# One more block of embeddings turned on VectorE, and GpSimd's gathers reordered, in a three-layer interaction network

## The diff under test

Block 4 joins the blocks that VectorE turns: GpSimd splits it (`split_turned(4)`), VectorE turns it after unit 11's product of layer 1, and its three reads into `back`, two casts and two subtractions go. For blocks 5 to 7 the first cast (`high`) moves from slot (first - 3, 3), where it stands ahead of the previous block's take of x1, to (first - 2, 0), behind it; the second (`mid`) moves one slot. GpSimd's order is written out anew: block 5's gathers have no wait for a cast before them, block 6 has five of its gathers ahead of `split_rest(5)` where it had four, block 7 six ahead of `split_rest(6)`, and the folds stand elsewhere. On the queue of SyncE block 2's store stands ahead of the rows of units 7 and 9, where it stood between them.

```diff
-STORE_BEFORE = {3: 1, 8: 2}
+STORE_BEFORE = {3: 1, 7: 2}
...
-TURNED = 4
+TURNED = 5
...
         if s >= TURNED:
-            put(first - 3, 3, "high", s)
-            put(first - 2, 1, "mid", s)
+            put(first - 2, 0, "high", s)
+            put(first - 2, 2, "mid", s)
...
-TURN_AT = {4: 2, 7: 3}
+TURN_AT = {4: 2, 7: 3, 11: 4}
...
             fold_z12(0)
             after(1, 7, 4, 2, 5)
             after(1, 8, 4, 5, 8)
+            after(1, 9, 5, 0, 2)
+            split_turned(4)
             fold_z12(1)
-            after(1, 9, 5, 0, 3)
-            split_rest(4)
-            after(1, 10, 5, 3, 4)
-            split_low(4)
-            after(1, 11, 5, 4, 6)
+            after(1, 10, 5, 2, 5)
             fold_z3(0)
-            after(1, 12, 5, 6, 8)
-            for s in (6, 7):
-                n = 4 * s - 11
-                after(1, n, s, 0, 2)
-                fold_z12(s - 4)
-                after(1, n + 1, s, 2, 4)
-                split_rest(s - 1)
-                gather(s, 4, 5)
-                split_low(s - 1)
-                after(1, n + 2, s, 5, 6)
-                fold_z3(s - 5)
-                after(1, n + 3, s, 6, 8)
+            after(1, 12, 5, 5, 8)
+            after(1, 13, 6, 0, 2)
+            fold_z12(2)
+            gather(6, 2, 5)
+            split_rest(5)
+            after(1, 15, 6, 5, 6)
+            split_low(5)
+            gather(6, 6, 8)
+            fold_z3(1)
+            after(1, 17, 7, 0, 3)
+            fold_z12(3)
+            after(1, 18, 7, 3, 6)
+            split_rest(6)
+            gather(7, 6, 7)
+            split_low(6)
+            gather(7, 7, 8)
+            fold_z3(2)
             fold_z12(4)
             split_rest(7)
             split_low(7)
```

## The program it belongs to

```python
e = jnp.stack([tbl_f[ids[:, f]] for f in range(32)], axis=1)   # x0: (2048, 32, 16)
xk, outs = e, []
for W in (W0, W1, W2):                                        # W0 (32, 32, 64), W1 and W2 (32, 64, 64)
    xk = relu(einsum('bmd,bhd,mhk->bkd', e, xk, W))
    outs.append(sum(xk, axis=2))
z = concatenate(outs, axis=1)                                 # (2048, 192)
h = concatenate([z, dense_ctx], axis=1)
h = maximum(h @ W_top1 + b_top1, 0)
h = maximum(h @ W_top2 + b_top2, 0)
y = h @ W_top3
```

## The kernel as it stood

| | |
|---|---|
| time, median of 3 runs | 236.26 us (230.71 to 236.36) |
| the profiled execution | 231.42 us, span 229.6 us on its slowest core |
| span of the other cores | 220.4 to 228.9 us |
| mean granted TensorE clock | 0.940 to 0.961 of full speed |
| busy TensorE | 178.7 us, 78% |
| busy VectorE | 158.9 us, 69% |
| busy GpSimd | 103.9 us, 45% |
| busy ScalarE | 99.8 us, 43% |
| chain that ended last | DMA 32%, TensorE 31%, GpSimd 13%, VectorE 7%, ScalarE 6% |

### Profiler output for the unedited kernel

One profiled execution on the slowest core, in us unless ns is written; L12 is line 12 of the kernel. 1 busy time (PEld: TensorE's weight loads), 2 busy tenths in 40 slices (PEclk: granted clock), 3 DMA queues, 4 the chain that ended last, 5 costly groups with the idle time before them and its releaser, 6 DMA issues.

```text
span 229.6 us, 2838 instructions; the slowest of 8 cores (220.4 to 229.6 us)
## 1 busy us (share of the span) xinstructions
PE 178.7 (78%) x1050; PEld 82.6 (36%) x1050; DVE 158.9 (69%) x94; ACT 99.8 (43%) x198; POOL 103.9 (45%) x145
## 2 busy tenths in 40 slices
PE   0106559877999796999069982999739999999995
PEld 0103223533645332433023421333214334753574
DVE  0445499249998997697093975569385999984920
ACT  2003537742486638660357608364155633212212
POOL 3774446356774617880287506620060501400840
PEclk9999997999999999999859997799958999999999
DMA  5948399719244374948267390299507780000000
GB/s 122 300 101 187 36 192 208 145 12 190 20 105 86 90 149 113 204 71 177 45 189 159 43 217 7 47 223 212 116 0 184 184 183 3 0 0 0 3 0 0
DMA packets 15168, 24.80 MB, mean 108 GB/s; under 512 B 10274, under 2 KB 11572, under 8 KB 12724
## 3 DMA queue, kind: packets, MB, share of 16 engines
q10 hardware_dynamic: 2242, 14.70, 27.7%
q1 hardware_dynamic: 10866, 9.41, 19.6%
q0 software_dynamic: 2048, 0.53, 3.1%
HBM read 24.10 MB, written 0.53 MB: 107 GB/s over the span
## 4 chain that ended last, share of the span: by engine, by line
DMA 32%; PE 31%; POOL 13%; issue 8%; DVE 7%; ACT 6%; SPq 2%; ACTq 1%; DVEq 0%
PE accs L882 17%; DMA emb<-in_table,idx 14%; DMA back<-x_rows 12%; POOL emb L383 8%; DMA x_rows<-emb 5%; PE acc L842 4%; PE accs L878 3%; ACT quad L537 3%; DVE prod L748 3%; PE quad L814 2%; DVE x L703 2%; POOL x L412 2%; PE quad L894 2%; POOL x L420 2%; SPq L340 2%
## 5 line engine op out<-in xcount | busy, mean ns | idle before, releaser
L882 PE MATMUL accs<-prod,w2s 128*64 128x512 f32 x224 | 113.6, 613 | 1.1 <-DVE prod L748 1.1
L882 PE MATMUL accs<-prod,w1s 128*64 128x512 f32 x224 | 113.8, 613 | 0.1
L748 DVE TENSOR_TENSOR prod<-kept,quad 128x2048 f32<-128x2048 f32 x31 | 71.0, 2295 | 21.4 <-ACT quad L537 17.2
L748 DVE TENSOR_TENSOR prod<-kept,xp 128x2048 f32<-128x2048 f32 x29 | 66.4, 2290 | 16.3 <-ACT xp L561 14.2
L383 POOL DMA_INDIRECT emb<-in_table,idx x64 | 61.3, 957 | 31.5 <-issue 15.2
L814 PE MATMUL quad<-x,select 128*64 128x512 bf16 x186 | 42.4, 423 | 36.9 <-ACT kept L526 19.4
L882 PEld LDWEIGHTS accs<-prod,w1s 128*64 128x64 f32 x224 | 31.3, 142 | 35.5 <-issue 27.7
L517 ACT ACTIVATE sq<-quad 128x512 f32<-128x512 f32 x40 | 23.7, 598 | 42.6 <-PE quad L814 40.3
L526 ACT COPY kept<-quad 128x512 f32<-128x512 f32 x52 | 29.7, 587 | 23.1 <-PE quad L814 20.2
L814 PEld LDWEIGHTS quad<-x,select 128*64 128x64 bf16 x186 | 13.0, 118 | 68.0 <-issue 35.2
L882 PEld LDWEIGHTS accs<-prod,w2s 128*64 128x64 f32 x224 | 31.4, 142 | 6.9 <-issue 2.8
(11 more groups left out here) (65 smaller groups left out, 109.0 us busy)
## 6 DMA issues: line engine op xcount, KB each, us to landing
kept<-x_rows ACTq DMA_DIRECT2D x26, 512.0 KB, 6.3
kept<-x_rows SPq DMA_DIRECT2D x10, 512.0 KB
top<-in_top ACTq DMA_DIRECT2D x1, 1026.0 KB, 5.5
emb<-in_table,idx POOLq DMA_INDIRECT x64
back<-x_rows SPq DMA_DIRECT2D x12, 64.0 KB, 6.3
select<-in_select SPq DMA_DIRECT2D x1, 544.0 KB
all_in<-in_w_all SPq DMA_DIRECT2D x1, 512.0 KB, 4.8
w1s<-in_w SPq DMA_DIRECT2D x1, 512.0 KB
```

What stands on the lines that cost most here:

```text
L748: nc.vector.tensor_tensor(products_of(layer, q), kept[:, q % KEPT, :, :], x.unsqueeze(1).to_broadcast([128, GT, BLK]), ALU.mult).then_inc( ...
L882: last = mm(accs[64 * (layer - 1):64 * layer, s % 2, :], wk[layer][:, t, :], made, start=t == 0, stop=t == 15)
```

## Timing with the edit

Faster: a run takes 6.8% less time than it did.

The changed kernel takes 215.62 us (median of 10 runs, 212.74 to 230.04); the kernel before took 234.45 us in the 10 runs beside them. Two of the ten runs, at 228.82 and 230.04 us, had cores of one die at granted clocks of 0.82 to 0.89; every ratio and mean span here is of fast runs alone, without these two. The ratio is 0.932, with a 95% interval of 0.9227 to 0.9413. The profiled execution took 215.99 us, with a span of 213.6 us on its slowest core, 206.6 to 211.7 us on the others and a mean granted clock of 0.967 to 0.976.

What follows compares the result with a forecast made beforehand. The prediction took a loop of gather, store, read back and cast, no engine, as the limit from block 4 on. 108 + 45 + 63.5 = 216.5 us, with 1.8 us between span and time, gave about 218 us, range 211 to 226.

Steps and rivals of the forecast that it cites:

- The loop: From block 4 on, gather, store, read-back and cast bound the kernel; ScalarE's first cast waits 25.7 us in four waits.
- Block 5's read at about 108 us: Block 5's gathers wait for no cast, so its read ends at about 108 us, where it ended at 112.45.
- way to no gain: Row loads crowd block 5's read to 112 us again, TensorE stalls, block 4's turn adds 2.34 us: about 234 us.
- Two blocks in not much less than 45 us: From block 5's read to block 7's, 52.9 us fall to 45, floored by TensorE's 22.3 busy us a block.
- From block 7's read to the end, 63.5 us: From block 7's read to the span's end, 64.2 us become 63.5, as x1 is already through.
- The casts behind x1: In blocks 5 to 7, x1 no longer stands behind the first cast; VectorE had stood idle 17.2 us for x1.
- Block 2's gathers landing sooner: With unit 7's rows out of their way, block 2's gathers may gain 0 to 3 us, lost again in TensorE's order.

## Looking back

### Why the direction and the time came out as predicted, and which terms were wrong

The main cause is GpSimd's new order for the gathers of blocks 6 and 7. In the kernel before, that order alone gave a ratio of 0.9453 (0.9349 to 0.9556) of the 0.932 of the whole change; when it was taken out of the changed kernel, the ratio rose to 0.9712 (0.9519 to 0.9905), and with the casts' places taken out as well to 0.9922 (0.9766 to 1.0078).

- **The loop: right.** The prediction said that no engine is the limit in the middle of the kernel, but a loop of gather, store, read back, cast and subtraction, in which a late read makes the next one late. In the profile before, the first casts of blocks 5, 6 and 7 stood 25.5 and 27.4 us apart on the slowest core, each behind a wait for its read (TensorE's emptiest slices lie at 109 to 115, 138 to 143 and 166 to 172 us, the last two a few us later than the prediction read them); after the change they stand 20.0 and 18.7 us apart, and the last two wait for nothing. On all eight cores the way from block 5's cast to block 7's went from 46.4 to 55.9 us to 38.6 to 39.9 us. ScalarE's later work did not start past a cast that waited 9.67 us, nor GpSimd's past its subtraction, which waited 12.24 us. The Trainium skill, PSUM — Partial Sum Buffer, section Engine vs sequencer instructions, says that the queues of ScalarE, VectorE and GpSimd are strictly first in, first out; this trace agrees.
- **Block 5's read at about 108 us instead of 112.45 us: wrong.** It ended at 113.49 us on the slowest core; over eight cores the cast behind it starts at 109.0 us on average, where it started at 109.9 us. The gathers did come free of the casts' waits: block 5's last one left at 92.31 us, where it had left at 95.98 us, although GpSimd stood 4.8 us for VectorE's product of unit 12 (at 87.26 us, before at 87.72 us). The transfers behind the gathers took the gain back; the prediction's sum had nothing for that, only its way to no gain. On average over the cores the last gather left 4.2 us earlier, but from there to the issue of the reads it took 8.3 us instead of 7.0, and from the issue to the cast 10.0 us instead of 8.1. A part of the second is a load of 1,026 KB of the last layers' weights, which the cast's later place lets out ahead of the cast: with that load moved out of the read's way this took 8.4 us. In that run the reads were issued later, so the cast still came at 109.2 us on average; why the gathers take longer to land stays open. So the way to no gain that the prediction named, block 5's read as late as before because other loads crowd it, came true in that first half. The time fell all the same, since the reads of blocks 6 and 7 no longer came late behind it.
- **Two blocks in not much less than 45 us: wrong the other way.** They took 152.26 - 113.52 = 38.7 us. The floor was TensorE's whole busy time divided by eight blocks, 22.3 us a block. That was wrong twice. The whole busy time also holds the work at the start and the end: the two blocks' 114 and 106 instructions were busy 21.5 and 20.2 us before, 20.9 us a block. And this was inflated by the clock: they ran at a granted clock of 0.87, and took 18.98 and 18.22 us at 1.00. A busy time that was taken while an engine stood and started again is no floor.
- **From block 7's read to the end, 63.5 us: mis-sized.** Counted from block 7's first cast, which no longer waits for its read, it measured 61.3 us, because the product with x2 follows the cast sooner: 161.00 - 152.26 = 8.7 us, where there were 11.6. The cast now stands behind the take of x1 (1.46 and 0.77 us on ScalarE), which stood between the two. The two larger errors, block 5's read 5.5 us too early and the two blocks 6.3 us too long, nearly cancelled; that 218 us came so near to the 215.62 measured is in good part luck.
- **The casts behind x1: right in kind, second in worth.** (VectorE multiplies by x1 in layer 1 and by x2 in layer 2.) x1 no longer waits for a read. With the casts put back alone the kernel took 218.08 us, ratio 0.9359 (0.9244 to 0.9474), an interval that overlaps that of the whole change. With the casts in their new place but GpSimd's order put back, the waits came back as waits for x2, 26.2 us in three.
- **Block 2's gathers landing sooner: right, and lost again, but elsewhere.** The prediction had the gain lost in TensorE's order. The last gather took 5.69 us where it had taken 8.24 us, and block 2 was turned at 46.86 us instead of 49.57 us; block 3 was turned at 62.04 us instead of 62.76 us, after a wait of 1.9 us for its own parts, whose last gather took 6.01 us to land.

By the slowest core the intervals overlap, and the rest of the gain can't be split. The mean span of the eight cores scatters less from run to run, and splits it:

| kernel | mean span of the eight cores |
|---|---|
| the changed kernel | 208.4 to 209.6 us |
| the same, the weight load moved | 208.4 and 208.9 us |
| the casts put back | 212.7 to 213.4 us |
| GpSimd's order for blocks 6 and 7 put back | 218.1 and 219.0 us |
| both put back | 221.1 to 223.4 us |
| the kernel before, on the chip of the four above | 224.4 to 226.3 us |
| GpSimd's order alone in the kernel before, on another chip | 212.7 to 214.6 us |
| the kernel before, on that chip | 222.2 to 224.0 us |

GpSimd's order is worth 9 to 10 us wherever the casts stand, the casts' place some 4 us whichever the order, and the turn of block 4, block 5's gathers and block 2's store some 3 us together. These three are not separated from one another. Nor are the parts of GpSimd's order: the gathers set ahead of the subtractions, the folds set behind the gathers, and the waits for VectorE's products that fell away.

### What to carry to other kernels

Where a block's load is prepared by an engine that also waits for the previous block's load, count what that engine still has to do between the wait and the next block's last load; here that way lost 3.5 us for block 6 and 4.8 us for block 7, and with that order alone the way from block 5's cast to block 7's fell from 50.0 to 41.7 us on average over the cores. Work that doesn't depend on the wait goes ahead of it, and work that nobody is waiting for, such as the folds, goes behind what feeds the loop. Moving the waiting instruction past one consumer hands much of the wait to the next; here it was worth some 4 us, against 9 to 10 us for the order that took the wait away. It can also let a large load out ahead of the transfer that it waits for. A lower bound for a busy engine should be taken from a stretch in which it didn't stand still, and from the work of that stretch alone.

### What the runs showed of the hardware

Standing still cost TensorE twice. After the 8.53 us hole behind block 5's read its matmuls ran slower for some microseconds; the timeline of TensorE in the changed kernel (start us, us, engine, line):

```profile
114.80 0.64 PE L817 MATMUL quad<-x,select 128*64 128x512 bf16 x2 [8.53 <-ACT kept L529]
115.23 1.06 PE L885 MATMUL accs<-prod,w1s 128*64 128x512 f32 x1
...
116.08 1.06 PE L885 MATMUL accs<-prod,w1s 128*64 128x512 f32 x1
...
119.10 0.59 PE L885 MATMUL accs<-prod,w1s 128*64 128x512 f32 x1
...
119.53 0.59 PE L885 MATMUL accs<-prod,w1s 128*64 128x512 f32 x1
```

From start to start there are 0.85 us at 115 us and 0.43 us at 119 us, a factor of two; the granted clock was 0.50 from 114.8 to 117.5 us and 1.00 from 119.1 to 123 us. The Trainium skill, TensorE: Matmul & The Clock Gate, part 1 (The HAM clock gate), gives the two clocks as 1.2 and 2.4 GHz; the factor in this trace agrees. The kernel before had such a hole in each of three blocks, and a granted clock of 0.87 in the last two of these stretches, against 1.00 after.
